# Cross-attention and a top-2 expert layer: routed rows that carry their gates, three parts, gathers in sets of four batches

**Trace summary.** The page is one execution under the profiler, slowest core; times in us unless marked ns, Lnnn a source line. Parts: engine busy times, 40 slices in busy tenths (PEclk is TensorE's granted clock), DMA queues, the critical chain, the costliest instruction groups (busy, mean ns, idle before and its releaser), DMA issues.

```text
span 1136.3 us, 29498 instructions
## 1 busy us (share of the span) xinstructions
PE 944.6 (83%) x10016; PEld 771.7 (68%) x10016; DVE 913.0 (80%) x2026; ACT 688.6 (61%) x1454; POOL 756.5 (67%) x1052
## 2 busy tenths in 40 slices
PE   5867799999999998999999699884767887676654
PEld 5556678887887877787887588764666876543432
DVE  4666688998897987897998899885585779888786
ACT  3545587777776776676776477653556775453232
POOL 3232477558787877777787477876766338888875
PEclk9878799999999999999999799997998999999686
DMA  8051232533443433232333353453335445452422
GB/s 265 2 157 31 34 62 52 141 61 63 68 76 57 74 63 68 57 76 60 73 73 63 81 73 62 73 131 70 89 111 165 130 132 147 136 147 82 129 95 77
DMA packets 209713, 102.40 MB, mean 90 GB/s; under 512 B 143489, under 2 KB 201505, under 8 KB 208577
## 3 DMA queue, kind: packets, MB, share of 16 engines
q1 hardware_dynamic: 201376, 83.72, 33.2%
q0 software_dynamic: 8192, 16.79, 4.9%
HBM read 39.65 MB, written 31.46 MB: 63 GB/s over the span
## 4 chain that ended last, share of the span: by engine, by line
PE 37%; POOL 18%; issue 15%; DMA 14%; DVE 12%; ACT 2%; SPq 1%; POOLq 0%; DVEq 0%; ACTq 0%
DMA OT_lo<-O_lo 9%; PE S L1153 6%; PE Q L1219 6%; DMA Yr<-ys,pos_y 5%; DVE X L1059 4%; POOL O_lo L511 4%; POOL Yr L538 4%; PE W L1093 3%; PE W L1106 3%; PE W L1094 3%; PE W L1095 3%; POOL xs L431 3%; PE W L1108 3%; PE W L1107 3%; POOL hA_lo L532 3%
## 5 line engine op out<-in xcount | busy, mean ns | idle before, releaser
L961 DVE TENSOR_TENSOR pt_lo<-Q,pt_hi 77x512 f16<-77x512 f32 x256 | 164.6, 680 | 44.6 <-ACT pt_hi L622 44.2
L511 POOL TENSOR_TENSOR O_lo<-O,O_hi 128x512 f16<-128x512 f32 x128 | 146.8, 1166 | 36.0 <-ACT O_hi L630 21.4
L622 ACT ACTIVATE pt_hi<-Q 77x512 f16<-77x512 f32 x256 | 144.6, 590 | 24.5 <-PE Q L1219 23.4
L431 POOL DMA_INDIRECT xs<-x2cat,pos x128 | 134.3, 1049 | 31.1 <-issue 31.1
L1219 PE MATMUL Q<-ident,P 128*77 128x128 f32 x1024 | 152.2, 283 | 1.3 <-ACT P L605 1.1
L538 POOL DMA_INDIRECT Yr<-ys,pos_y x128 | 124.1, 970 | 35.2 <-issue 29.1
L1153 PE MATMUL S<-G,xTm 128*128 128x462 f32 (+1 forms) x384 | 145.3, 514 | 0.6 <-ACT G L612 0.6
L1206 PE MATMUL S<-v_hi,pt_hi 96*128 96x65 f16 x1024 | 108.0, 198 | 30.3 <-DVE P L930 27.9
L1219 PEld LDWEIGHTS Q<-ident,P 128*77 128x77 f32 x1024 | 125.8, 153 | 2.7 <-ACT P L605 1.4
L1106 PE MATMUL W<-wo_hi,OT_hi 128*128 128x128 f16 x512 | 93.3, 225 | 37.1 <-DMA OT_lo<-O_lo 36.2
L1206 PEld LDWEIGHTS S<-v_hi,pt_hi 96*128 96x128 f16 x1024 | 95.8, 98 | 40.4 <-DVE P L930 32.4
(11 more groups left out here) (211 smaller groups left out, 3317.1 us busy)
## 6 DMA issues: line engine op xcount, KB each, us to landing
xg<-xs SPq DMA_DIRECT2D x80, 128.0 KB, 2.3
ys<-ysb SPq DMA_DIRECT2D x40, 256.0 KB, 2.3
xp<-x2cat SPq DMA_DIRECT2D x64, 64.0 KB, 1.5
xg<-xp SPq DMA_DIRECT2D x16, 256.0 KB, 3.1
y_out<-X SPq DMA_DIRECT2D x16, 256.0 KB, 3.7
X<-x_in SPq DMA_DIRECT2D x1, 2304.0 KB, 10.3
xs<-x2cat,pos POOLq DMA_INDIRECT x128, 2.4
xs<-zero_in SPq DMA_DIRECT2D x16, 128.0 KB, 2.5
```

What stands on the lines that cost most here:

```text
L431: pool.indirect_dma_start(out=xs_d[0 if b < PART[0] else 1][:, :], out_offset=index(pos, b, k), in_=x2cat[:, b % RING, :], in_offset=None) ...
L511: pool.tensor_tensor(O_lo[:, half_], O[:, (t + 1) % 2, half_], O_hi[:, half_], ALU.subtract).then_inc(s["p_Olo"], 1)
L622: act.activation(pt_hi[0:NK, j % 2, c * 512:(c + 1) * 512], QB[q_bank(j, c)][0:NK, :], ACT.Copy).then_inc(s["a_PThi"], 1)
L961: dve.tensor_tensor(pt_lo[0:NK, j % 2, c * 512:(c + 1) * 512], QB[q_bank(j, c)][0:NK, :], pt_hi[0:NK, j % 2, c * 512:(c + 1) * 512], ALU.s ...
```

**Old kernel.**

- time, median of three: 1134.44 us
- profiled execution: 1138.15 us, span 1136.3 us
- busy, share of span: PE 83%, DVE 80%, POOL 67%, ACT 61%
- mean granted TensorE clock: 0.932 of full speed
- chain that ended last, by engine: PE 37%, POOL 18%, issue 15%, DMA 14%, DVE 12%
- chain, lines of the gathers: DMA `Yr` 5%, DVE `X` L1059 4%, POOL `Yr` L538 4%

**Reference program.**

```python
x = x + attention(layernorm(x), ctx)            # x: 64 x 128 x 128, ctx: 64 x 77 x 96, 16 heads of 64
x2 = layernorm(x).reshape(-1, 128)              # 8192 rows
logits = x2 @ router_w.T                        # 8 experts
_, idx = top_k(softmax(logits), 2)
gate[row, idx] = logits[row, idx]               # zero elsewhere
moe = sum(gate[:, e:e+1] * ((silu(x2 @ w1[e].T) * (x2 @ w3[e].T)) @ w2[e].T) for e in range(8))   # hidden 176
x = x + moe + (silu(x2 @ sw1.T) * (x2 @ sw3.T)) @ sw2.T                                          # shared expert
```

**Patch.** There are three parts of 24, 24 and 16 batches, so 16, 16 and 12 routed steps, 44 in all, and 60 steps with the shared ones. A row in `xs` grows from 256 to 264 half-words and carries its gate, which GpSimd copies in ahead of each scatter. The result is multiplied by that gate as it leaves PSUM, on ScalarE in four pieces, or, for odd steps below 16, on VectorE in one operation. Gathers are then plain: four batches a set, two sets in the ring, and VectorE adds a set in two operations at steps fixed ahead. GpSimd makes the low half of `hA` up to step 15, VectorE from there on. Shared rows come transposed by DMA, and the shared steps begin with the last part's batches. The tables are spread over six slots. The residual moves to the start of the next slot, slots inside the steps move to their end, and later results alternate between two PSUM banks.

```diff
-PART = [40, 24]
+PART = [24, 24, 16]
+NP = len(PART)
...
-            def scatter(b):
-                pool.wait_ge(s["p_pos"], b // CB + 1)
-                pool.wait_ge(s["p_x2lo"], b + 1)
-                for k in range(2):
-                    pool.indirect_dma_start(out=xs_d[0 if b < PART[0] else 1][:, :], out_offset=index(pos, b, k), in_=x2cat[:, b % RING, :],
-                                            in_offset=None).then_inc(s[f"sc{b % RING}"], 16)
+            def set_gate(b, k):
+                pool.wait_ge(s["p_pos"], b // CB + 1)
+                pool.wait_ge(s["d_gate"], b // CB + 1)
+                if k == 0:
+                    pool.wait_ge(s["p_x2lo"], b + 1)
+                    if b >= RING:
+                        scattered(pool, b - RING)
+                else:
+                    pool.wait_ge(s[f"sc{b % RING}"], 32 * (b // RING) + 16)
+                col = k * CB + b % CB
+                pool.tensor_copy(x2cat[:, b % RING, 2 * D:2 * D + 2].bitcast(F), best[:, b // CB, col:col + 1]).then_inc(s["p_gate"], 1)
...
+            def gather(q, k, i):
+                b = q * GB + i
+                pool.indirect_dma_start(out=Yr[:, q % YR, k, i * D:(i + 1) * D], out_offset=None, in_=ys_d[batch_part(b)][:, :],
+                                        in_offset=index(pos_y, b, k)).then_inc(s[f"ga{q % YR}"], 16)
...
+            for q in range(NS):
+                p = batch_part(q * GB)
+                if q * GB == sum(PART[:p]):
+                    for r in range(3):
+                        pool.wait_ge(s[f"st_y{r}"], 16 * len(range(r, first_of(p + 1), 3)))
+                    pool.wait_ge(s["d_posy"], p + 1)
+                if q >= YR:
+                    pool.wait_ge(s["e_add"], 2 * (q - YR + 1))
                 for k in range(2):
...
+                    for i in range(GB):
+                        gather(q, k, i)
...
-                act.activation(ysb[:, m % 3, :], WB[2][:, :], ACT.Copy).then_inc(s["g_y"], 1)
+                for i in range(GB):
+                    cols = slice(i * D, (i + 1) * D)
+                    last = act.activation(ysb[:, m % 3, cols], y_bank(m)[:, cols], ACT.Copy, scale=gate_of(m, i))
+                last.then_inc(s["g_y"], 1)
...
+            def low_A(n):
+                wait(dve, "g_hA", n + 1)
+                wait(dve, "f_y", n - HR + 1)
+                dve.tensor_tensor(hA_lo[:, n % HR, :], hA[:, n % 2, :], hA_hi[:, n % HR, :], ALU.subtract).then_inc(s["e_loA"], 1)
...
+            def add_gathered(q):
+                gathered(dve, q)
+                if add_at[q] >= shared_at(q):
+                    wait(dve, "e_X", ORDER.index(q) + 1)
                 for k in range(2):
...
+                    wait(dve, "e_add", 2 * q + k)
+                    dve.tensor_tensor(X4(q), X4(q), Yr[:, q % YR, k, :], ALU.add).then_inc(s["e_add"], 1)
...
+        PACE = 2.75
+        add_at, free = {}, 0.0
+        for q in range(NS):
+            ready = first_of(batch_part(q * GB) + 1) + LAG + 2
+            free = max(free, ready) + PACE
+            add_at[q] = int(free) + 2
...
-                if t in TAB_SLOT:
-                    tables(TAB_SLOT.index(t))
+                for p in range(NP):
+                    if on(t - TAB_SLOT[p], 0, TAB_PIECES):
+                        tables(p, t - TAB_SLOT[p])
...
-                sp.dma_start(xg[:, n % XG, :, :], xp_d[k * NT:(k + 1) * NT, :].rearrange("(i p) n -> p i n", p=128)).then_inc(ring, 16)
+                sp.dma_start(turned_in(n), xp_d[k * NT:(k + 1) * NT, :], transpose=True).then_inc(ring, 16)
```

More of the change, by code:

```diff
@@ L74, in sem @@
             return stack.enter_context(nc.semaphore(name))
-        xs_d = [nc.dram_tensor(f"xs{p}", (XROWS, 2 * D), HF).ap() for p in range(2)]
-        ys_d = [nc.dram_tensor(f"ys{p}", (PGRAN[p] * GRAN, D), F).ap() for p in range(2)]
+        xs_d = [nc.dram_tensor(f"xs{p}", (XROWS, XC), U16).ap() for p in range(NP)]
+        ys_d = [nc.dram_tensor(f"ys{p}", (PGRAN[p] * GRAN, D), F).ap() for p in range(NP)]
         xp_d = nc.dram_tensor("xp", (NB * NQ, 2 * D), HF).ap()
@@ L249, in stored, with gathered, shared_at, first_of @@
         def stored(eng, b):
-            wait(eng, f"xp{b % RING}", 16 * (b // RING + 1))
-        def part_of(n):
-            return 0 if n < ROUTED[0] else 1
+            wait(eng, f"xp{b % 4}", 16 * (b // 4 + 1))
+        def gathered(eng, q):
+            wait(eng, f"ga{q % YR}", 16 * 2 * GB * (q // YR + 1))
+        def shared_at(q):
+            return NR + ORDER.index(q) + LAG + 1
+        def part_of(n):
+            return sum(n >= sum(ROUTED[:p + 1]) for p in range(NP - 1))
+        def first_of(p):
+            return sum(ROUTED[:p])
+        def batch_part(b):
+            return sum(b >= sum(PART[:p + 1]) for p in range(NP - 1))
+        LAST_TURN = max(t for t in range(TAIL) if any(turns(t)))
+        Y_TWO = LAST_TURN - LAST
+        def y_bank(m):
+            return QB[1] if m > Y_TWO and m % 2 else WB[2]
+        def y_on_act(m):
+            return m % 2 == 0 or m >= LOW_POOL
+        def y_out(eng, m):
+            wait(eng, "g_y", sum(y_on_act(i) for i in range(min(m + 1, NR))))
+            wait(eng, "e_y", sum(not y_on_act(i) for i in range(min(m + 1, NR))))
+        def rows_of(n):
+            r = n % XG
+            return xg_early[:, r, :] if r < XG_EARLY else xg_late[:, r - XG_EARLY, :]
+        def rows_in(n):
+            return rows_of(n).rearrange("p (i n) -> p i n", n=XC)
+        def turned_in(n):
+            return rows_of(n)[:, 0:2 * NT].rearrange("p (k n) -> p k n", k=2)
+        def gate_of(n, i):
+            return rows_in(n)[:, i, 2 * D:2 * D + 2].bitcast(F)
+        def rows_loaded(eng, n):
+            eng.wait_ge(s[f"xg{n % XG}"], sum(32 if m < NR else 16 for m in range(n % XG, n + 1, XG)))
+        PACE = 2.75
[4 more added lines that the diff above has]
+            add_at[q] = int(free) + 2
+        n_end = max(add_at.values()) + 1
+        OUT_ORDER = sorted(range(NS), key=lambda i: max(NR + i + LAG + 1, add_at[ORDER[i]]))
+        LOW_POOL = ROUTED[0]
         block = stack.enter_context(nc.Block())
@@ L297, in load_rows @@
                 if n >= XG:
-                    wait(sp, "f_T", n - XG + 1)
+                    y_out(sp, min(n - XG, NR - 1))
+                    wait(sp, "f_B", n - XG + 1 if n - XG >= NR else 0)
+                if n == XG_EARLY:
+                    sp.wait_ge(s["s_O"], 3 * NB)
                 ring = s[f"xg{n % XG}"]
@@ L301, in load_rows @@
                     p = part_of(n)
-                    first = 2 * (n - (ROUTED[0] if p else 0))
-                    if n in (0, ROUTED[0]):
-                        sp.wait_ge(s["zs"], 32)
+                    first = 2 * (n - first_of(p))
+                    if first == 0:
+                        sp.wait_ge(s["zs"], 16 * NP)
                         sp.wait_ge(s[f"zx{p}"], 16 * E)
@@ L355, in _ @@
                     store_rows(LAST + n + 1 - 4)
-                if LAST + n == TAB_SLOT[1]:
-                    clear_edges(1)
+                if n > 0 and LAST + n - TAB_PIECES in TAB_SLOT:
+                    clear_edges(TAB_SLOT.index(LAST + n - TAB_PIECES))
                 if on(n - LAG - 1, 0, NR):
@@ L361, in _ @@
                     load_rows(n + 3)
-            for k in range(NS):
-                store_out(k)
+            for i in OUT_ORDER:
+                store_out(i)
             sp.wait_ge(s["st_out"], 16 * NS)
[L366 to L378, removed]
         @block.gpsimd
@@ L425, in index, with scatter, scatters @@
                 return bass.IndirectOffsetOnAxis(ap=of[:, b // CB, col:col + 1], axis=0)
[L427 removed]
+            def set_gate(b, k):
                 pool.wait_ge(s["p_pos"], b // CB + 1)
[L429 to L432 removed]
+                pool.wait_ge(s["d_gate"], b // CB + 1)
[7 more added lines that the diff above has]
+                pool.tensor_copy(x2cat[:, b % RING, 2 * D:2 * D + 2].bitcast(F), best[:, b // CB, col:col + 1]).then_inc(s["p_gate"], 1)
+            def scatter(b, k):
+                pool.indirect_dma_start(out=xs_d[batch_part(b)][:, :], out_offset=index(pos, b, k), in_=x2cat[:, b % RING, :].bitcast(U16),
+                                        in_offset=None).then_inc(s[f"sc{b % RING}"], 16)
+            def scatters(t):
+                one, two = t - S_SCATTER, t - S_SCATTER - 1
+                if on(two, 0, NB):
+                    set_gate(two, 1)
+                if on(one, 0, NB):
+                    set_gate(one, 0)
+                if on(two, 0, NB):
+                    pool.wait_ge(s["p_gate"], 2 * two + 2 + (two + 1 < NB))
+                    scatter(two, 1)
+                if on(one, 0, NB):
+                    pool.wait_ge(s["p_gate"], 2 * one + 1)
+                    scatter(one, 0)
             def x2_rows(t):
@@ L532, in low, with work @@
                 pool.tensor_tensor(hA_lo[:, n % HR, :], hA[:, n % 2, :], hA_hi[:, n % HR, :], ALU.subtract).then_inc(s["p_loA"], 1)
```

(181 more changed lines are left out.)

116 lines of the change are left out of this document (52 added, 64 removed).

**After the run.** Slower: a run takes 1.4% more time than it did.

The changed kernel takes 1148.38 us (median of ten runs, 1143.09 to 1159.52) beside 1134.01 us of the kernel before: ratio 1.0143, interval 1.0112 to 1.0174. The kernel is slower by 1.4%, where 1082 us had been forecast. The profiled execution took 1145.29 us, span 1143.1 us.

The account below looks back on a forecast made before the run. It took gathers to set the pace from step 28 before the change, and the 60 steps after it: step 16 at 880 us, 44 steps for 194, about 8 behind, giving 1082 us, range 1045 to 1115.

Parts of the forecast that it names:

- Step 16 at 880 us: Feed-forward stage: step 28 at 936 us, less 12 steps of 4.17 us, gives 886 us; less 6 us is 880.
- splitting the tables removes most of one 10.0 us stall, 6 us net: Before the feed-forward steps: most of one TensorE stall goes, some returns in the pieces and GpSimd's copies; 6 us net gain.
- GpSimd has two more copies per batch: On GpSimd: two added copies per batch, given no size of their own, counted within the 6 us net gain.
- Steps at 4.4 us: Feed-forward stage from step 16: VectorE comes to roughly 4.1 us a step, taken as 4.4; 44 steps make 194 us.
- VectorE at 5.7 us a step: Feed-forward steps: VectorE, in order between adds, low halves and steps, slows to this pace, ending at 1139 us; slower 0.06.
- ScalarE's result: Feed-forward steps: the result in four pieces on ScalarE costs more than the present 578 ns, estimated 1.2 us.
- VectorE's low half: Feed-forward steps: VectorE takes over the low half of hA, 1155 ns on GpSimd, perhaps 0.7 us there.
- The change moves the gathers off the path: Feed-forward stage: gathers start near step 20 instead of 28; a set's 7.6 us of issue fits inside 2.75 steps.
- The last set's gathers, add and store about 8 us: End of the kernel, behind the last step: the final set's gathers, add and store add about 8 us.

**Why the prediction was wrong.**

**The main cause of the slowdown is where the pieces of the tables stand in the attention slots.** These are the tables that map steps to experts, 22 small operations each, now cut into six pieces in six slots. They run on VectorE at the end of a slot, between its last low half and the next slot's first reduction. With nothing but their place changed, to a point earlier in the same slots, the changed kernel took 1116.51 us (0.9825 of the kernel before) instead of 1148.38 (1.0143). Put alone into the kernel before, the pieces at the slot's end made 1.0078 (1147.31 us), and moved earlier 0.9933 (1130.49 us). Both pairs of intervals lie apart.

The forecast was a sum: step 16 of the feed-forward stage at 880 us, 44 more steps at 4.4 us, and 8 us behind them, 1082 us in all. In the profile of the changed kernel the three terms are 924.8, 196.2 and 22.1 us, 1143.1 together.

- **Step 16 at 880 us, from "splitting the tables removes most of one 10.0 us stall, 6 us net": wrong by 45 us, the step that failed.** The wait that the profile named did go, but the pieces cost more than it. The old lump cost 9.8 us of slot time (87.6 us for seven slots that take 77.8 without a table). Two tables in pieces cost 19.8 and 14.4 us, computed in one slot each 9.4 and 10.9 us, and there are two in the attention because the first two of three parts end there. With the pieces moved earlier in the slots, step 16 comes at 897.1 us: their place is 27.7 of the 45 us. I spread the work by its size and did not look at what else ran at that point of the slot. The first table's operations take 13.5 us in pieces at the slot's end, 8.1 us as a lump and 6.1 us in pieces moved earlier: two of them took 0.96 and 1.10 us where they met GpSimd's low half of O, a 128x512 subtraction, and 0.20 and 0.18 where they did not. The rows ahead of the forecast held a sign of it: VectorE's `hC_s` of 48x512 took 1093 ns there, with GpSimd's low half of `hA` beside it, and takes 745 ns in the changed kernel where GpSimd only gathers. The Trainium skill, "SBUF — State Buffer", section "SBUF: two separate sides", says that VectorE and GpSimd share a pair of ports, and that for some pairs of their instructions it is an exclusive lock whose loser "fully blocks"; the trace agrees for that subtraction, since the slow operations end where its two instructions do (at 495.28 and 496.42 us, beside 495.24, an estimate, and 496.38). It does not show a wait beside every GpSimd instruction: VectorE's next two took their usual 0.18 and 0.17 us beside the 0.80 us instruction of GpSimd that followed.
- **Beyond their own 13.5 us, the first table's pieces cost another 6.3 us**, in slots of which two, of 15.6 and 14.6 us, had a granted clock of TensorE of 0.79 and 0.88, both a mix of the levels 1.2 and 2.4 GHz (1.00 in a slot without a piece, and in the same two with the pieces moved). How the cost splits between the collision, the place at the head of the next slot's chain and the clock was not tried: moving the pieces took all three away.
- **"GpSimd has two more copies per batch" was counted as small.** Leaving one of them out changed the stretches with tables in the attention by under 2 us; in the steps one of the copies has to wait for the batch's first scatter to land. With the second gate left out, steps 3 to 16 took 64.0 us instead of 69.5 and the kernel 1.0061 instead of 1.0143.
- **"Steps at 4.4 us": right.** 43 steps took 196.2 us with one stall (step 17 comes 12.7 us after step 16, with TensorE waiting 6.7 us for a load of rows), 4.37 us each without it. So the one way to end slower that the forecast named, VectorE at 5.7 us a step, did not come about. The estimates behind it were near: 4 x 363 ns for ScalarE's result (1.2 us forecast, 1.45 measured) and 692 ns for VectorE's low half (0.7 forecast).
- **"The change moves the gathers off the path": right, though they still last 192 us.** They do start near step 20, as forecast (at 945.0 us, beside step 19 at 946.4), but that step came late, and they now follow the steps' schedule. With half of them left out, and the pieces moved, the steps kept their pace (169.6 and 170.0 us for 39 steps). In the kernel before they did set the end: with the pieces moved there, the first gather came 12.3 us earlier (923.6 and 935.9 us) and the span ended 11.6 us earlier.
- **"The last set's gathers, add and store about 8 us": 22.1 us.** The last sets can only be gathered when an earlier set has been added; leaving out half the gathers saves 3.7 us of it. The other 10 us over the forecast were not tried apart.

From step 16 on the change gains most of what was meant: 248.8 us became 218.3, where 202 had been forecast. Before step 16 it loses 37 us, 29 of them by the last slot of the attention. What stays open: the product of step 0 to that of step 16 takes 92.6 us in the changed kernel, and 74.2 in the kernel before with the pieces moved; the second gate accounts for 6 us of that (86.7 without it), the rest was not tried. Nor was a difference of about 8 us that profiles show by slot 30, before any table (387.5 to 392.4 us in three profiles without the change's other parts, 394.9 to 400.4 in five with them).

**What to carry to other kernels.**

Do not price small operations on VectorE by their size alone: here the same 22 took 6.1 or 13.5 us by where they stood. Look at both timelines, VectorE's and GpSimd's, at the point where they are to go. A stall cut into pieces can cost more than the stall, as here when every piece stood at a slot's end, right ahead of the next slot's first reduction. Put where VectorE waited for ScalarE, clear of GpSimd's long subtractions, the first table's pieces cost 4.7 us instead of 19.8. Where one part of a change moves the start of a stage, its later gain is seen only after that loss is taken out, so try the parts alone.

**What the runs showed of the hardware.**

An operation on 32 numbers of one partition took 0.96 us beside GpSimd's 128x512 subtraction and 0.20 us without it, and the profile counts all of it as busy time of VectorE, none as a wait. A gather of 128 rows holds GpSimd for 0.95 us, and the next begins 0.30 us later, 1.26 us from start to start, where the time from the rows of the kernel before had been taken as 0.947.
